# Third and fourth layer of a mixer kernel: fp32 down product, ranking of twelve steps moved and joined, low weight halves on VectorE

**Profiler page.** How to read it: one execution, slowest core, us unless ns; L and a number is a source line. 1 busy time by engine, 2 the same in 40 slices (tenths; PEclk the granted TensorE clock), 3 DMA queues, 4 the chain that set the end, 5 groups by cost and what they waited for, 6 DMA issues and landing times.

```text
span 808.9 us, 12840 instructions
## 1 busy us (share of the span) xinstructions
PE 581.1 (72%) x3608; PEld 501.3 (62%) x3608; DVE 572.3 (71%) x1368; ACT 477.5 (59%) x1065; POOL 266.7 (33%) x269
## 2 busy tenths in 40 slices
PE   6559999999999996779200055756756879998960
PEld 6558998999999985658100034545535668776750
DVE  6789776657676756769698867887653766678662
ACT  4645665656655534589798947775323556665530
POOL 0777763000730017200000001230677710176274
PEclk9999999999999999999655559987756989999995
DMA  9938542112421011000000040000113322255342
GB/s 338 353 117 309 181 110 70 45 31 71 106 60 41 24 57 50 20 1 0 0 0 0 0 152 4 1 1 0 41 52 95 108 64 78 85 130 147 86 137 62
DMA packets 67248, 65.25 MB, mean 81 GB/s; under 512 B 8304, under 2 KB 56944, under 8 KB 67184
## 3 DMA queue, kind: packets, MB, share of 16 engines
q1 hardware_dynamic: 58992, 47.52, 18.9%
q0 software_dynamic: 8192, 16.92, 7.4%
HBM read 31.34 MB, written 33.07 MB: 80 GB/s over the span
## 4 chain that ended last, share of the span: by engine, by line
PE 44%; DVE 20%; ACT 15%; POOL 7%; issue 7%; DMA 5%; SPq 1%; POOLq 0%; DVEq 0%; ACTq 0%
PE bank L568 4%; POOL xrows L1988 4%; PE bank L556 4%; PE bank L869 3%; ACT gate_s L1085 3%; PE bank L547 3%; PE bank L549 3%; PE bank L548 3%; DMA xg<-xrows 2%; PE bank L591 2%; ACT gate_s L1097 2%; POOL xrows L1953 2%; PE bank L504 2%; PE bank L506 2%; PE bank L505 2%
## 5 line engine op out<-in xcount | busy, mean ns | idle before, releaser
L1967 POOL DMA_INDIRECT hrow<-yrows,idx x64 | 62.5, 976 | 159.8 <-DMA yrows<-ysb 141.2
L2001 POOL DMA_INDIRECT hsrow<-yrows,idx x64 | 60.6, 947 | 89.7 <-DMA yrows<-ysb 71.1
L1953 POOL DMA_INDIRECT xrows<-hrow,idx x64 | 66.7, 1042 | 40.4 <-DVE idx L1342 21.2
L568 PE MATMUL bank<-wall,hT_hi 128*128 (+1 forms) x255 | 78.4, 342 | 0.3 <-DVE wall L1307 0.3
L1988 POOL DMA_INDIRECT xrows<-hsrow,idx x64 | 61.8, 966 | 49.2 <-DVE idx L1342 30.0
L2007 POOL TENSOR_TENSOR wall<-wall_raw,wall 128x512 fp32r<-128x512 f32 x8 | 10.0, 1276 | 194.6 <-ACT wall L1177 194.6
L869 PE MATMUL bank<-wall,hT_hi 128*128 x170 | 62.3, 367 | 13.0 <-DVE hT_lo L1874 8.6
L1458 DVE SCALAR_TENSOR_TENSOR h<-bank,xg,silu 128x352 f32<-128x352 f32 x85 | 49.5, 582 | 21.9 <-ACT silu L984 18.1
L680 PE MATMUL bank<-con,tiny 128*1 128x128 f32 x5 | 1.7, 339 | 83.0 <-DVE tiny L1611 83.0
L1869 DVE TENSOR_TENSOR h<-bank,gelu 128x256 f32<-128x256 f32 x85 | 36.0, 424 | 33.4 <-ACT gelu L1245 30.3
L984 ACT ACTIVATE silu<-bank,xg 128x352 f32<-128x352 f32 x85 | 48.2, 567 | 16.1 <-PE bank L549 15.8
(11 more groups left out here) (317 smaller groups left out, 2036.8 us busy)
## 6 DMA issues: line engine op xcount, KB each, us to landing
yrows<-ysb SPq DMA_DIRECT2D x170, 64.0 KB
xrows<-zeros SPq DMA_DIRECT2D x11, 792.0 KB, 9.0
xg<-xrows SPq DMA_DIRECT2D x19, 264.0 KB
xg<-xrows SPq DMA_DIRECT2D x19, 256.0 KB
wall_raw<-in_w_up SPq DMA_DIRECT2D x8, 352.0 KB, 10.6
tok<-in_x SPq DMA_DIRECT2D x4, 512.0 KB, 8.8
wall_raw<-in_w SPq DMA_DIRECT2D x2, 1024.0 KB, 6.6
out<-orow SPq DMA_DIRECT2D x8, 256.0 KB, 2.3
```

Of the source, the lines that this page charges most:

```text
L568: last = pe.matmul(y, hT_hi[0:rows, n % 2, at], weights(n, rows, DOWN0 + 2 * P * c, 2 * P), start=(c == 0), stop=(c == 2))
L1953: nc.gpsimd.indirect_dma_start(out=xrows[c], out_offset=bass.IndirectOffsetOnAxis(ap=idx[:, k, s:s + 1], axis=0), in_=hrow[:, s, :], in_of ...
L1967: nc.gpsimd.indirect_dma_start(out=yg[:, k, s - STEP0[c], :], out_offset=None, in_=yrows[c], in_offset=bass.IndirectOffsetOnAxis(ap=idx[:, ...
L2001: nc.gpsimd.indirect_dma_start(out=yg3[q % 4][:, k, j, :], out_offset=None, in_=yrows3[c], in_offset=bass.IndirectOffsetOnAxis(ap=idx[:, k ...
```

**Timings so far.**

| what | value |
|---|---|
| time, median of 3 runs | 811.23 us (810.05 to 814.82) |
| the profiled execution's own time | 810.66 us |
| its span in the profile | 808.9 us |
| granted TensorE clock, mean | 0.881 |
| TensorE busy | 581.1 us, 72% |
| VectorE busy | 572.3 us, 71% |
| ScalarE busy | 477.5 us, 59% |
| GpSimd busy | 266.7 us, 33% |
| chain that ended last | PE 44%, DVE 20%, ACT 15%, POOL 7%, issue 7%, DMA 5% |

**Reference program.**

```python
# second layer, feed-forward part
o = act_qdq(gate * up)                       # 16-bit steps
return o @ lpbq_dequant(w_down).T            # weights in 4-bit steps, blocks of 32

# fourth layer, conditioning part: a recurrence over the steps
def step(h, z_t):
    gate = jax.nn.sigmoid(h @ Wh.T + z_t @ Wz.T + b)
    h_new = jnp.tanh(h * leak + gate * z_t)
    return (h_new, h_new)

# fourth layer, feed-forward part: two experts of eight for each row
logits = x @ Wg.T
top_v, top_i = jax.lax.top_k(logits, K)
gates = jax.nn.softmax(top_v, axis=-1)
onehot = jax.nn.one_hot(flat_e, E, dtype=jnp.int32)
pos = jnp.cumsum(onehot, axis=0) - 1
keep = pos_f < cap
exp_batches = zeros.at[flat_e, pos_safe].set(x[tok], mode='drop')
h = jnp.einsum('ecd,edf->ecf', exp_batches, W1)
inp, gate = jnp.split(h, 2, axis=-1)
h = jax.nn.gelu(inp, approximate=False) * gate
exp_out = jnp.einsum('eci,eid->ecd', h, W2)
```

**Change tried.** The down product of the second layer takes its operands in fp32, unsplit: the integers are turned back to numbers by ScalarE for the first third and by VectorE for the other two, and the three products per block become one fp32 product each. The ranking of the first chunk moves within its block. The second chunk's ranking moves behind the last step, and its slots are given within the first tiles of the last layer, from another bank. The low weight halves of the last layer are written by VectorE, in pieces, between the steps of the last two blocks. A few multiplications keep TensorE at work between the recurrence and the last layer.

```diff
 TAIL_PARTS = {s: p for p, (c, s, n) in enumerate(PARTS) if s not in SLOT_OF}
+L1_TURNS = [range(0, 4), range(4, 6), range(6, 9)]
 TURN_L1 = [TAIL[0] + 2, TAIL[0] + 4, TAIL[0] + 6]
...
 QUAD3_AT = {n: q for n, q in QUAD3_AT.items() if n < NTT3 + 3}
-ROUTE_AT = {(STEP03[c] + STEPS3[c]) // BS + 2: c for c in range(CHUNKS3 - 1)}
+ROUTE_BLOCK = (STEP03[0] + STEPS3[0]) // BS + 2
 MOST3 = max(STEPS3)
...
             ("wx_lo", [P, N], F32R)])
-        oq_hi, oq_lo, _ = [keep(n, s, d) for n, s, d in [
-            ("oq_hi", [P, 3, N], F32R), ("oq_lo", [P, 3, N], F32R), ("lstm_rest", [P, 640], F32)]]
+        oq, _ = [keep(n, s, d) for n, s, d in [("oq", [P, 3, N], F32), ("lstm_rest", [P, 2176], F32)]]
         cell = keep("cell", [P, P])
...
         layer1 = ExitStack()
-        (gate_s, l1_hi, l1_lo, sig_s) = [
+        (gate_s, l1_hi, l1_lo, l1_down, sig_s) = [
             layer1.enter_context(nc.sbuf_tensor(n, s, d)) for n, s, d in [
-                ("gate_s", [P, NB * 3 * N], F32), ("l1_hi", [P, 9, P], F32R), ("l1_lo", [P, 9, P], F32R),
-                ("sig_s", [P, 2, 3 * N], F32)]]
+                ("gate_s", [P, NB * 3 * N], F32), ("l1_hi", [P, 6, P], F32R), ("l1_lo", [P, 6, P], F32R),
+                ("l1_down", [P, 3, P], F32), ("sig_s", [P, 2, 3 * N], F32)]]
...
         HT3 = (Z, GV[3])
-        SCORES, COUNTS = (Z, TP, Y), (Z, TP, Z)
+        SCORES, COUNTS, COUNTS3 = (Z, TP, Y), (Z, TP, Z), (TP, Y, TP)
         ONE_BANK = 12
...
-            sp.wait_ge(oq_lo_done, 3 * NB)
+            sp.wait_ge(o_rest_done, 2 * NB)
             load_rows3(0)
...
                 need(pe, l1_lo_done, b)
-                for n in range(4 * b, min(4 * b + 4, 9)):
-                    last = pe.transpose(GV[3][:, n % 4 * P:(n % 4 + 1) * P], l1_q[:, n * P:(n + 1) * P], ident)
+                for k, n in enumerate(L1_TURNS[b]):
+                    last = pe.transpose(GV[3][:, k * P:(k + 1) * P], l1_q[:, n * P:(n + 1) * P], ident)
                 last.then_inc(l1T_mm, 1)
...
                     if s > TURN_L1[-1]:
-                        pe.wait_ge(l1_lo_done, 3)
+                        pe.wait_ge(l1_kept, 3)
                     keep_awake(2)
...
-            pe.wait_ge(l1_lo_done, 3)
+            pe.wait_ge(l1_lo_done, 2)
             pe.wait_ge(prep_act, 1)
...
+                pe.wait_ge(rstate_done, b * BS + BS + 1)
                 need(pe, hsrow_done, b)
...
                 pe.wait_ge(rstate_done, b * BS + BS + 1)
-                if b * BS in STEP03:
-                    need(pe, idx3_done, STEP03.index(b * BS))
+                if b * BS == STEP03[1]:
+                    pe.wait_ge(idx3_done, 1)
+                if b * BS == STEP03[2]:
+                    pe.wait_ge(scores_read, 2)
                 for t in range(b * BS, b * BS + BS):
...
                 pe.wait_ge(counts_done, CHUNKS + c + 1)
-                pe.matmul(TP[:, 256:256 + E], cst("before"), cnt3[:, c, :], start=True, stop=True)
-                pe.matmul(TP[:, 256 + E:256 + 2 * E], cst("ones"), cnt3[:, c, :], start=True, stop=True).then_inc(before_mm, 1)
+                pe.matmul(COUNTS3[c][:, 256:256 + E], cst("before"), cnt3[:, c, :], start=True, stop=True)
+                pe.matmul(COUNTS3[c][:, 256 + E:256 + 2 * E], cst("ones"), cnt3[:, c, :], start=True,
+                          stop=True).then_inc(before_mm, 1)
...
                     if main:
-                        pe.wait_ge(oq_lo_done, 3 * i + c + 1)
-                        product(GV[0][:, :], l1_hi[:, 6 + c, :], l1_lo[:, 6 + c, :], oq_hi[:, c, :],
-                                oq_lo[:, c, :], start=(c == 0), stop=(c == 2)).then_inc(o_mm, 1)
+                        if c == 0:
+                            pe.wait_ge(o_first_done, i + 1)
+                        else:
+                            pe.wait_ge(o_rest_done, 2 * i + c)
+                        pe.matmul(GV[0][:, :], l1_down[:, c, :], oq[:, c, :], start=(c == 0), stop=(c == 2)).then_inc(o_mm, 1)
+                if i == ROUTE_BLOCK:
+                    counted3(0)
                 if middle:
...
                     recur(i - 2, 3)
-                if i in ROUTE_AT:
-                    counted3(ROUTE_AT[i])
                 if middle:
...
             layer2(NB + 1, main=False, middle=False)
+            turn_states(NB - 1)
             logits(NB - 1)
-            turn_states(NB - 1)
+            keep_awake(2, GV[3], l1_hi[:, 0, :], l1_hi[:, 0:4, :].rearrange("p n d -> p (n d)"))
...
                 pe.wait_ge(ht3_lo_done, n + 1)
+                if n == 0:
+                    pe.wait_ge(idx3_done, 2)
                 need(pe, y3_done, y3_before(n))
...
-            pe.wait_ge(w2_lo_done, 1)
+            pe.wait_ge(w2_lo_done, E // 2)
             pe.wait_ge(w1_lo_done, E)
...
                     turn_x3(QUAD3_AT[n], 1 + sum(m <= n for m in GROUP3_AT if m >= 0))
+                if n == 0:
+                    counted3(1)
                 if n == 6:
...
                 act.wait_ge(l1T_mm, b + 1)
-                nc.scalar.copy(l1_hi[:, 4 * b:min(4 * b + 4, 9), :].rearrange("p n d -> p (n d)"),
-                               GV[3][:, 0:min(4, 9 - 4 * b) * P]).then_inc(l1_hi_done, 1)
+                some = L1_TURNS[b]
+                to = l1_hi[:, some.start:some.stop, :] if b < 2 else l1_down[:]
+                nc.scalar.copy(to.rearrange("p n d -> p (n d)"), GV[3][:, 0:len(some) * P]).then_inc(l1_kept, 1)
...
-                need(act, oq_lo_done, 3 * i + c - 2)
+                need(act, o_rest_done if c else o_first_done, 2 * i + c - 2 if c else i)
                 act.nop()
...
-            def high_o(i, c):
-
-                act.wait_ge(ot_done, 3 * i + c + 1)
-                need(act, o_mm, 3 * i + c - 2)
-                nc.scalar.activation(oq_hi[:, c, :], o_int[:, c * N:(c + 1) * N], ACT.Identity,
-                                     bias=col(NMAG)).then_inc(oq_hi_done, 1)
+            def first_o(i):
+
+                act.wait_ge(ot_done, 3 * i + 1)
+                need(act, o_mm, 3 * i - 2)
+                nc.scalar.activation(oq[:, 0, :], o_int[:, 0:N], ACT.Identity, bias=col(NMAG)).then_inc(o_first_done, 1)
...
                 if ahead:
-                    high_o(i + 1, 0)
+                    first_o(i + 1)
                 if tail:
...
                     recur_gate(i - 2, 3)
-                if ahead:
-                    high_o(i + 1, 1)
                 if tail:
                     recur_state(i - 2, 3)
-                if ahead:
-                    high_o(i + 1, 2)
                 high_weights3(i - 1)
...
                 round_o(0, c)
-                high_o(0, c)
+                if c == 1:
+                    first_o(0)
             layer2(0, middle=False, tail=False)
...
                     low_x1(TAIL_PARTS[s + 2])
-                if s - 1 in TURN_L1:
+                if s - 1 in TURN_L1[:2]:
                     low_l1(TURN_L1.index(s - 1))
             def low_l1(b):
-                dve.wait_ge(l1_hi_done, b + 1)
-                at = slice(4 * b, min(4 * b + 4, 9))
-                dve.tensor_tensor(l1_lo[:, at, :].rearrange("p n d -> p (n d)"), GV[3][:, 0:min(4, 9 - 4 * b) * P],
+                dve.wait_ge(l1_kept, b + 1)
+                at = slice(L1_TURNS[b].start, L1_TURNS[b].stop)
+                dve.tensor_tensor(l1_lo[:, at, :].rearrange("p n d -> p (n d)"), GV[3][:, 0:len(L1_TURNS[b]) * P],
                                   l1_hi[:, at, :].rearrange("p n d -> p (n d)").bitcast(F32),
...
-            def low_o(i, c):
-
-                dve.wait_ge(oq_hi_done, 3 * i + c + 1)
-                dve.scalar_tensor_tensor(out=oq_lo[:, c, :], in0=o_int[:, c * N:(c + 1) * N], scalar=MAGIC,
-                                         in1=oq_hi[:, c, :].bitcast(F32), op0=ALU.subtract,
-                                         op1=ALU.subtract).then_inc(oq_lo_done, 1)
+            def rest_o(i, c):
+
+                dve.wait_ge(ot_done, 3 * i + c + 1)
+                need(dve, o_mm, 3 * i + c - 2)
+                dve.tensor_scalar(oq[:, c, :], o_int[:, c * N:(c + 1) * N], MAGIC, None, ALU.subtract).then_inc(o_rest_done, 1)
...
                 dve.wait_ge(logit_mm, at.stop // BS)
-                link(dve, dve.tensor_copy(flat(part), TP[:, STEP03[c] * E:at.stop * E]))
+                dve.tensor_copy(flat(part), TP[:, STEP03[c] * E:at.stop * E]).then_inc(scores_read, 1)
+                dve.wait_ge(scores_read, c + 1)
                 link(dve, dve.tensor_reduce(rowst[:, 0, at], part, X, ALU.max))
...
                 dve.wait_ge(before_mm, CHUNKS + c + 1)
+                bank = COUNTS3[c]
                 if c == 0:
-                    dve.tensor_copy(earlier, TP[:, 256:256 + E])
+                    dve.tensor_copy(earlier, bank[:, 256:256 + E])
                 else:
-                    dve.tensor_tensor(earlier, earlier, TP[:, 256:256 + E], ALU.add)
-                dve.tensor_copy(cnt3[:, 8, :], TP[:, 256:256 + E])
```

(64 more changed lines are left out.)

**Predicted.** VectorE and ScalarE block work was taken to bound up to the first sixteen steps' ranking, then GpSimd's scatters. GpSimd starting 21 us sooner, 21.0 - 1.0 - 2.0 - 0.5 = 17.5 us, gave 793.5 us, between 784 and 803.

**Effect.** Faster: a run takes 1.5% less time than it did.

The changed kernel takes 797.49 us, the median of four runs (797.03 to 798.62), against 810.72 us (810.05 to 814.82) for the kernel before. The ratio is 0.9846, with a 95% interval from 0.9813 to 0.9880: about 13 us shorter.

A forecast was written before the change was run, and what follows sets the result against it.

The forecast's parts named there:

- Step 1: Before the first scatter, two VectorE low-half instructions take 6.48 us instead of about 1.4 while GpSimd subtracts; removal gains 5.0 us.
- Step 2: In the recurrence's blocks, simpler VectorE and ScalarE work without smaller GpSimd subtractions gains 1.5 us over six blocks, 9.0 us.
- Step 3: First ranking starts before the modulation and gives slots before the third step, taking away 7.0 of 11.4 us.
- Step 4: Before the last layer, scatters keep their length and the recurrence, freed of the second ranking, ends within about 1 us.
- Step 5: Among the last layer's first tiles, with VectorE on the path, working out the second chunk's slots gives back 2.0 us.
- The way to a slower time: Weight subtractions and fp32 product lengthen every step, TensorE's clock staying lower into the last layer: about 818 us, chance 0.04.

**Why the prediction was right, and which terms were off.**

The forecast was 793.5 us in a range of 784 to 803 us; 797.49 us was measured against 810.72 us before. The way, the range and the main mechanism were right. About 4.5 us of the forecast gain of 17.5 us did not come: the two profiled executions are 13.0 us apart. Two later terms came out near their size by luck.

**The main cause.** GpSimd's scatters of the first sixteen steps end the wait for the last layer's first rows, both in the kernel before and in the changed one, and the change lets them start 16.75 us sooner (569.42 to 552.67 us). If both traces are laid on one common point just ahead of the blocks, TensorE's transposition in the search for the largest value, it is 17.77 us. Undoing one part at a time shows what the parts are worth. With the weight subtractions back on GpSimd the scatters start 5.65 us later; with the first ranking back in its old places, 7.31 us; with the down product back in three parts, 4.71 us. The three add up to 17.67 us. That the sum fits so closely is partly luck, for each figure is from one trace, and single blocks differ by up to 1.7 us with the clock. In total time these kernels took 802.19, 805.48 and 805.93 us, against 810.16 us for the kernel before on the same chip and a ratio of 0.9846 for the full change. By the ratios that is 4.5, 9.4 and 8.3 us longer, each to within about 4 us.

The start of the last layer had a second condition, the end of the recurrence, and it moved along. In the changed kernel TensorE is through with the recurrence and idles for only 0.71 us until the scattered rows come, where it idled for 2.75 us before. With the weight subtractions back on GpSimd, or with the second chunk's ranking back in the recurrence's last block, it is the recurrence's end that sets the start. So still earlier scatters would have gained 0.7 us and no more.

The 17.77 us lie like this in the two traces. A block is counted from one third-layer sum to the next:

| stretch | before | after | gain |
|---|---|---|---|
| common point to the first block's sum | 20.22 | 18.86 | 1.36 |
| block | 11.77 | 10.90 | 0.87 |
| block | 12.75 | 11.34 | 1.41 |
| block | 12.73 | 11.35 | 1.38 |
| block with GpSimd's long subtraction | 17.64 | 11.86 | 5.78 |
| from there, with the ranking, to the first scatter | 21.45 | 14.48 | 6.97 |

**Step 1: GpSimd's long subtraction holds VectorE, 5.0 us.** Right in kind and nearly in size. With the subtractions back on GpSimd, a VectorE instruction of 0.29 us took 4.00 us and its block grew by 4.5 us.

**Step 2: 1.5 us a block over six blocks, 9.0 us.** This is the term that was mis-sized: about 6.3 us came. There are five such stretches ahead of the ranking and not six, and the four without the long hold gained 0.87 to 1.41 us each, 5.0 us together; the fifth gained 5.78 us, of which the hold is 4.5. The price of a block also took VectorE's low halves at their mean of 1.005 us, in which the long hold of step 1 is counted once more; without its 5.2 us the 22 of them have a mean of about 0.74 us.

The reason given, fewer instructions and no short holds, each with a price of its own, was only half right. With GpSimd's short subtractions back alone, or with the three-part product back alone, the blocks at full clock stayed at 11.2 to 11.4 us. Only with both, in the kernel before, was such a block 12.75 us. The traces show how the two meet. In the kernel before, two low halves are written beside the short subtractions:

```profile
...
506.47 2.52 POOL L2007 TENSOR_TENSOR wall<-wall_raw,wall 128x512 fp32r<-128x512 f32 x2 [10.29 <-ACT wall L1177]
506.94 0.82 DVE L1793 TENSOR_SCALAR lsc<-lsc 128x4 f32<-128x4 f32 x1
507.90 2.24 DVE L1757 SCALAR_TENSOR_TENSOR oq_lo<-sig_s,oq_hi 128x512 fp32r<-128x512 f32 x2
...
```

With the three-part product and no subtractions on GpSimd, the same instructions take:

```profile
...
508.38 0.17 DVE L1802 TENSOR_SCALAR lsc<-lsc 128x4 f32<-128x4 f32 x1
508.68 1.26 DVE L1766 SCALAR_TENSOR_TENSOR oq_lo<-sig_s,oq_hi 128x512 fp32r<-128x512 f32 x2
...
```

So 1.6 us of VectorE's time in the kernel before's block is hold, and the chain of waits goes through those low halves. Without the hold, or with the simple product and 0.9 us of hold, the chain goes through ScalarE instead and the block is 11.2 to 11.4 us. What counts is how far the hold and the extra work together push VectorE past ScalarE, not each by itself.

**Step 3: the first ranking moves 7.0 us ahead.** Right: 7.3 us with it undone, and 6.97 us between the two traces.

**Step 4: the scatters' length is unchanged, and the recurrence ends in time or up to about 1 us late.** The 1.12 us measured match the 1.0 us charged by luck. The recurrence ended 0.7 us early, and it was the scatters that grew: from the first to the thirty-second passed 40.81 us, against 39.68 us in the kernel before. GpSimd's indirect DMAs took longer while VectorE made the weight subtractions. In the changed kernel's timeline the last ones before the transfer, and VectorE's subtractions beside them, read:

```profile
...
587.41 1.18 POOL L2020 DMA_INDIRECT xrows<-hsrow,idx  x1 [0.30 <-issue]
...
590.18 1.28 POOL L2020 DMA_INDIRECT xrows<-hsrow,idx  x1 [0.30 <-issue]
591.77 1.40 POOL L2020 DMA_INDIRECT xrows<-hsrow,idx  x1 [0.30 <-issue]
...
```

```profile
...
589.35 1.29 DVE L1845 TENSOR_TENSOR wall<-wall_raw,wall 128x512 fp32r<-128x512 f32 x2
...
591.66 1.29 DVE L1845 TENSOR_TENSOR wall<-wall_raw,wall 128x512 fp32r<-128x512 f32 x2
...
```

An undisturbed one takes 0.96 us. With the subtractions on GpSimd, ahead of the scatters, the thirty-two took 39.27 us. The work moved from GpSimd to VectorE thus stretches the scatters by 1.1 to 1.5 us, where 0.5 us was charged to it.

**Step 5: the second chunk's slots among the first tiles, 2.0 us.** The sum fits, the term does not: from the first turn to the end the changed kernel takes 2.63 us more than the kernel before. With the second ranking back in the last block that stretch was 4.3 us shorter, so the ranking costs about twice what was charged, and 1.7 us came back in the last layer from something that no run explains. That kernel's last layer also began 3.7 us later, and its time was the same (796.50 us). What the change gives up in the last layer is what it wins at the end of the recurrence.

**What was not in the sum.** The changed kernel reaches the start of the stretch 1.02 us later. Kernels with the same code ahead of that point differ there by 1.9 us, so these traces can't tell it from spread.

**The way to a slower time**, longer steps and a low clock into the last layer, did not come, or hardly. The block with six of the weight subtractions took 11.28 us, against 10.86 us with them on GpSimd. In the first 15 us of the last layer the granted clock was 0.73 in the kernel before and in the changed one: that stretch ran at the lower clock for part of the time in both, no more after the change than before it.

**What to carry to other kernels.**

Find what ends the wait at the stage's border, here GpSimd's scatters, and price each part of a change by how much sooner that may start. Then look for what comes second at that border: here the recurrence's end was only 0.7 us behind, and parts that shorten it (the second ranking) were worth nothing by themselves. Multiply a gain per block only by the blocks that run at that pace in the trace, and ask for each cost in it whether it would still show with the other one gone. Work that two engines can't do side by side delays the other from either side: moved from GpSimd to VectorE, the weight subtractions stopped delaying VectorE by 4 us and began to stretch GpSimd's scatters by 1.1 to 1.5 us.

**What the runs showed of the hardware.**

- A VectorE instruction of 0.29 us with two SBUF inputs took 4.00 us beside a GpSimd subtraction of 4.70 us and ended with it. One with a single input, fp32 in SBUF, was held too: 1.35 us in place of 0.42 us beside GpSimd's short subtractions. The reverse also shows: indirect DMA instructions of GpSimd took up to 1.40 us in place of 0.96 us beside VectorE's two-input subtractions.
- The fp32 product over 512 columns is no gain for TensorE. At a granted clock of 1.00 four records took 1.88 us, which is 0.94 us for one product; the three fp32r parts of one start 0.23 us apart at that clock, 0.70 us for all three. The product's gain lies with ScalarE and VectorE, which need not split its operands.
- VectorE's one-input instruction on 128x512 fp32 took 0.418 us where the two-input one takes 0.683 us. By the Trainium skill, page "VectorE: DVE Perf Modes", section "The perf-mode tier table", an fp32 `tensor_scalar` from SBUF runs at twice the rate of `tensor_tensor`. The trace agrees if about 0.15 us of each is a fixed part, an estimate from these two figures.
- The granted clock fell in different blocks of kernels whose code is the same there: from 500 to 512 us it was 1.00 in the changed kernel and 0.86 in two kernels that differ from it only elsewhere or on GpSimd. The block with the fall took 13.0 us in place of 11.34 us in both, so single blocks are to be compared only at equal clock.
